# Where tile 3's first sum, three table loads, a weight split and a one-hot stand around the first group of a graph layer

### Which function is being tuned?

```python
xn = _layernorm(x)
# graph part: h = xn @ W.T; out[dst] += dinv[src]*dinv[dst]*h[src]; a*xn + (1-a)*(out + b)
# mix part: k, v normalized per head; kv = k^T v / N; gelu((q kv + xn) @ w1 + b1) @ w2 + b2 + xn
x = x + gnn(xn, edge_index, W, b, alpha) + mix(xn, ...)
# expert part, for each of 8 experts e: relu(bn(x @ W1[e])), relu(bn(h @ W2[e])), h @ Wo[e] + bo[e]
x = x + sum_e softmax(mean(xn2) @ Wr + br)[e] * y[e]      # xn2 = _layernorm(x)
```

### Which lines change?

On TensorE, `agg(3, 0)` goes from ahead of the attention's small products to behind `mlp(0)`, and `agg(4, 0)` from behind `project_mlp(3)` to ahead of it. On ScalarE two one-element activations load the function tables of Gelu and Sqrt ahead of their use, and `softmax(0)` goes ahead of `agg_low(4)`. On VectorE the split of expert 0's weights and the one-hot of tile 4's first half go between `agg_cut(0, 2)` and `add_agg(2)`, `add_agg(3)` goes ahead of `residual(0, 2)`, and `softmax(0)` ahead of `agg_add(1, 0)`. The evacuation of tile 2 goes one turn later. No arithmetic is changed.

```diff
--- before.py
+++ after.py
@@ -40,7 +40,7 @@
 WIN = 2304
 UNIT_TURNS = {8: (0, 0), 12: (0, 1), 15: (1, 0), 19: (1, 1), 22: (2, 0), 25: (2, 1)}
 HOT_TURNS = {4: (0, 0), 6: (0, 1), 9: (1, 0), 13: (1, 1), 16: (2, 0), 20: (2, 1), 23: (3, 0)}
-EVAC_TURNS = {13: 0, 20: 1, 26: 2}
+EVAC_TURNS = {13: 0, 20: 1, 27: 2}
 EARLY = 4
 ORDER_TURN, FLAG_TURN = 6, 10
 CHECK_TURN = 20
@@ -674,10 +674,10 @@
                 act.activation(aT[:, 0, :, :], MT.rearrange("p (c n) -> p c n", c=2), ACT.Copy)\
                     .then_inc(S["mt_hi"], 1)
 
-            for t in range(NT + 2):
+            for t in range(NT + 3):
                 if EARLY <= t < NT:
                     kv_high(t)
-                if t >= 2:
+                if 2 <= t < NT + 2:
                     kv_deviation(t - 2)
                 if t in EVAC_TURNS:
                     agg_low(EVAC_TURNS[t])
@@ -759,8 +759,13 @@
                 act.dma_start(wraw[:, e - 1, :, :, :], wffn_d[:, e, :, :, :]).then_inc(S[f"w_in{e}"], 16)
 
 
+            def load_table(function, at):
+
+                act.activation(lg2[:, 0, at:at + 1], epsc[:P, :], function)
+
             load_weights(1)
             load_weights(2)
+            load_table(ACT.Gelu, 0)
             agg_high(0, 2)
             for c in range(2):
                 act.wait_ge(S["g_ps"], c + 1)
@@ -768,6 +773,7 @@
             act.wait_ge(S["g_act"], 2)
             act.activation(gT[:, 0, :, :], t2[:, :, :], ACT.Copy).then_inc(S["g_hi"], 1)
             load_weights(3)
+            load_table(ACT.Sqrt, 1)
             agg_low(TG - 1)
             agg_high(0, 3)
             for t in range(TG):
@@ -781,8 +787,8 @@
             weights_high(1)
             expert_relu(0, 0, 0)
             expert_high(0, 0, 0)
+            softmax(0)
             agg_low(TG)
-            softmax(0)
             weights_high(2)
 
             def group(g, prepare, ahead):
@@ -1197,7 +1203,6 @@
             add_agg(0)
             agg_cut(0, 1)
             agg_own(0, 2, ags[:, 2, :])
-            weights_low(0)
             dve.wait_ge(S["wm_ps"], 1)
             dve.wait_ge(S["wm_hi"], 2)
             for c in range(2):
@@ -1322,6 +1327,8 @@
 
             add_agg(1)
             agg_cut(0, 2)
+            one_hot(TG, 0)
+            weights_low(0)
             add_agg(2)
             mlp(0)
             agg_sum(TG - 1, ags[:, TG - 1, :])
@@ -1330,10 +1337,9 @@
             agg_cut(0, 3)
             residual(0, 1)
             scales(0, 0)
+            add_agg(3)
             residual(0, 2)
             scales(0, 1)
-            add_agg(3)
-            one_hot(TG, 0)
             residual(0, 3)
             scales(0, 2)
             x2_cut(0, 0)
@@ -1579,7 +1585,6 @@
             pe.matmul(KS[:, 0:D], ones[:P, :], T["vsum"][:, :], start=True, stop=True).then_inc(S["kv_sum"], 1)
 
             agg_transpose(0, 0)
-            agg(TG - 1, 0)
             pe.wait_ge(S["kvs_sb"], 1)
             pe.wait_ge(S["col_in"], 16)
             for h in range(2):
@@ -1716,14 +1721,15 @@
 
 
             mlp(0)
+            agg(TG - 1, 0)
             project_agg(2)
             agg(TG - 1, 1)
             for t in range(3):
                 project_mlp(t)
             agg_transpose(0, 3)
             project_agg(3)
+            agg(TG, 0)
             project_mlp(3)
-            agg(TG, 0)
             for t in range(TG):
                 x2_transpose(0, t)
             layer1(0, 0)
```

### Where does the old version spend its time?

How to read it: one execution, slowest core, us unless ns; L and a number is a source line. 1 busy time by engine, 2 the same in 40 slices (tenths; PEclk the granted TensorE clock), 3 DMA queues, 4 the chain that set the end, 5 groups by cost and what they waited for, 6 DMA issues and landing times.

```text
span 793.5 us, 12655 instructions
## 1 busy us (share of the span) xinstructions
PE 715.3 (90%) x4190; PEld 604.7 (76%) x4190; DVE 504.8 (64%) x1059; ACT 430.1 (54%) x710; POOL 498.0 (63%) x493
## 2 busy tenths in 40 slices
PE   1677999677898979999899999999999999989896
PEld 1555777464676858888788888888899999989896
DVE  7988977674568546656566566665656556645544
ACT  2975433244565535654556545665555656656663
POOL 7116777777778877777777777777277767710000
PEclk9956999898899999999999999999999999999999
DMA  9738667578333353343543334433334444300000
GB/s 316 281 97 263 187 194 228 186 245 311 93 102 105 96 166 115 106 116 106 166 129 108 108 105 158 126 107 114 89 98 121 126 140 120 111 24 1 21 2 17
DMA packets 52481, 105.19 MB, mean 133 GB/s; under 512 B 13217, under 2 KB 29363, under 8 KB 52240
## 3 DMA queue, kind: packets, MB, share of 16 engines
q0 software_dynamic: 22608, 62.29, 26.9%
q1 hardware_dynamic: 28816, 36.79, 13.9%
q10 hardware_dynamic: 1008, 5.51, 1.8%
HBM read 88.21 MB, written 19.62 MB: 136 GB/s over the span
## 4 chain that ended last, share of the span: by engine, by line
POOL 41%; PE 33%; issue 15%; DVE 5%; DMA 4%; ACT 1%; POOLq 0%; ACTq 0%; SPq 0%; DVEq 0%
POOL G L501 40%; PE bank L1495 5%; PE bank L1658 3%; PE bank L1660 3%; PE bank L1659 3%; PE bank L1639 3%; PE bank L1640 3%; PE bank L1625 3%; PE bank L1645 3%; PE bank L1627 3%; PE bank L1626 3%; DMA G<-table_d,win 2%; DVE oneB L880 1%; DVE oneA L880 1%; POOL table_d L516 1%
## 5 line engine op out<-in xcount | busy, mean ns | idle before, releaser
L501 POOL DMA_INDIRECT G<-table_d,win x450 | 472.0, 1049 | 157.5 <-issue 134.7
L714 ACT ACTIVATE t<-bank,bnbi,bnsc 128x512 f32<-128x512 f32 (+2 forms) x224 | 155.9, 723 | 143.7 <-PE bank L1645 72.6
L1221 DVE TENSOR_TENSOR h<-t,h 128x1024 fp32r<-128x1024 f32 (+2 forms) x112 | 121.5, 1093 | 160.6 <-ACT h L724 160.4
L724 ACT ACTIVATE h<-t 128x1024 fp32r<-128x1024 f32 (+2 forms) x112 | 105.6, 950 | 56.4 <-PE bank L1660 56.0
L1495 PE MATMUL bank<-G,oh 128*128 128x512 f16 x450 | 114.2, 402 | 19.1 <-DMA G<-table_d,win 19.1
L1658 PE MATMUL bank<-whi,h 128*128 128x256 f32 (+1 forms) x400 | 114.2, 285 | 3.5 <-DVE acc L1318 3.5
L1659 PE MATMUL bank<-wlo,h 128*128 128x256 f32 (+1 forms) x400 | 112.9, 282 | 0.0
L1660 PE MATMUL bank<-whi,h 128*128 128x256 f32 (+1 forms) x400 | 112.8, 282 | 0.0
L1495 PEld LDWEIGHTS bank<-G,oh 128*128 128x128 f16 x450 | 59.8, 141 | 56.5 <-issue 22.6
L1625 PE MATMUL bank<-x2T,whi 128*128 128x512 f32 (+2 forms) x224 | 88.1, 393 | 0.9 <-DVE x2T L1238 0.9
L1627 PE MATMUL bank<-x2T,wlo 128*128 128x512 f32 (+2 forms) x224 | 82.7, 369 | 0.0
(11 more groups left out here) (240 smaller groups left out, 1186.9 us busy)
## 6 DMA issues: line engine op xcount, KB each, us to landing
G<-table_d,win POOLq DMA_INDIRECT x450, 2.8
xnT_d<-xT SPq DMA_DIRECT2D x25, 256.0 KB, 2.9
wraw<-wffn_in ACTq DMA_DIRECT2D x7, 768.0 KB, 8.0
gT<-xnT_d SPq DMA_DIRECT2D x4, 1024.0 KB, 5.9
xc_d<-x_in SPq DMA_DIRECT2D x1, 3200.0 KB, 16.7
bs<-xc_d SPq DMA_DIRECT2D x25, 128.0 KB, 2.3
bs<-self_d SPq DMA_DIRECT2D x25, 128.0 KB, 3.2
x_all<-x_in SPq DMA_DIRECT2D x3, 768.0 KB, 10.9
```

What stands on the lines that cost most here:

```text
L501: pool.indirect_dma_start(G[:, u, s, :], None, table_d, bass.IndirectOffsetOnAxis(ap=win[:, t, u * US + s, 0:1], axis=0),).then_inc(S[f"ga ...
L714: act.activation(buf[:, c, 0:n], banks[c][:, 0:n], ACT.Relu, bias=bnbi[:, l, e, c:c + 1], scale=bnsc[:, l, e, c:c + 1]).then_inc(S[name + ...
L724: act.activation(hi[:, 0, :, 0:n], buf[:, :, 0:n], ACT.Copy).then_inc(S[name + "_hi"], 1)
L1221: dve.tensor_tensor(hi[:, 1, :, 0:n], buf[:, :, 0:n], hi[:, 0, :, 0:n].bitcast(f32), ALU.subtract)\
```

### How fast was the old version?

| Engine | busy us | share of the span |
|---|---|---|
| TensorE (PE) | 715.3 | 90% |
| VectorE (DVE) | 504.8 | 64% |
| GpSimd (POOL) | 498.0 | 63% |
| ScalarE (ACT) | 430.1 | 54% |

### What was expected?

Gathers bound the kernel until about 492 us; tile 4's first starts some 4.8 us late, perhaps half a microsecond is given back, and some 4.5 us of longer waiting carries to the end: 802.3 us, range 798 to 806.

### What happened to the run time?

Change in run time: +0.53%.

The changed kernel takes 802.84 us (median of 20 runs, 798.49 to 806.75), the kernel before 797.67 us in the same sessions (20 runs). The medians lie 5.2 us apart. The measured ratio is 1.0053, with a 95% interval of 1.0037 to 1.0069; it is not the quotient of the two medians (1.0065), and it stands for 3.0 to 5.5 us. The kernel is slower, clear of the noise, but within 1%. The profiled execution took 802.45 us, with a span of 800.7 us. That of the kernel before, 795.22 us, is 2.45 us under its median, so the two traces lie further apart than the medians.

What follows compares the result with a forecast made beforehand.

Steps and rivals of the forecast that it cites:

- this mechanism: Tile 4's gathers write the half of G that tile 3's moved first sum reads, so they start some 4.8 us late.
- the gathers set the pace up to about 492 us: Until about 492 us TensorE waits for gathers, so time it saves before then ends as a longer wait.
- a late gather moves the end: Tile 4's late gather makes TensorE wait some 4.5 us longer for tile 5's first half, carried to the end.
- the MLP's products would end 2.1 us earlier: VectorE's matrix copy starts 2.07 us earlier; the MLP's products end near 166.7 us instead of 168.8.
- The handover to GpSimd: Tile 4's first gather: forecast near 168.9 us, from 166.7 plus 2.16 for the sum, with no handover term.
- 4.5 us of lag: TensorE's longer wait for tile 5's first half, carried to 492 us and to the end.
- its other side: The gathers make up the lag, disturbed less by weight loads, and the 2.07 us gained upstream stays: 796 us.
- The half microsecond: Later evacuation of tile 2: may give back half a microsecond of the gather's 4.8 us delay.
- the early table loads and the moved split shorten the stretch: Stretch of the MLP's products: both changes shorten it, but it has slack against the gathers; no size given.

### Why was the prediction right in its outcome and off in several terms?

**The main cause, forecast and shown.** GpSimd gathers edge rows into a buffer G of two halves, and a sum is the nine products in which TensorE reads one half. The kernel became slower because tile 3's first sum, moved behind the MLP's products, kept GpSimd from gathering tile 4 into the half of G that the sum reads. GpSimd stood still for 6.56 us, tile 4's gathers began at 171.13 instead of 164.07 us, and the kernel took 802.84 instead of 797.67 us. With that sum alone put back the changed kernel took 797.48 us; with that move alone made, the kernel before took 803.91 us. With the sum at a third place, behind the attention's first small products, where it ends in time, the kernel took 796.27 us. The prediction gave 802.3 us and this mechanism.

The Trainium skill, "DMA: Bandwidth & Descriptors", section "Anatomy of one DMA — SWDGE (gpsimd) path", says that DMA engines do not wait on semaphores: the wait is made by the engine that issues the transfer, before it dispatches. The trace agrees: the 6.56 us stand as idle time of GpSimd between two issues, and tile 4's gathers begin 7.06 us later.

**That the gathers set the pace up to about 492 us, and a late gather moves the end: right.** The lag was 7.06 us at tile 4's gathers and 5.61 us at the last wait of the middle part (497.38 against 491.77 us), and stayed: at the wait near the end it was 5.56 us (704.49 against 698.93). TensorE's order against it was worth nothing: with tile 4's first sum put back behind the last MLP product, the first expert's products started 1.41 us earlier and the kernel still took 803.9 us.

**That the MLP's products would end 2.1 us earlier: wrong.** They ended at 168.37 instead of 168.80 us, 0.43 us earlier, as they had begun (165.34 against 165.77 us). The copy of the attention's matrix did start 2.27 us earlier (157.26 against 159.53), but the products with that matrix, behind it, took longer. From their first start to the end of the last they went from 161.07 to 163.84 us before and from 158.78 to 163.42 after: 2.77 and 4.64 us. The first four of them in the kernel before:

```profile
161.07 1.13 PE L1596 MATMUL bank<-wsm,p_rT 128*128 128x256 f32 x4 [0.54 <-DVE p_rb L1196]
```

In the kernel after they took 2.08 us, from 158.78 us on. The granted clock says why; in the table of stretches it is the number behind POOL's count, first in the kernel before:

```profile
155.00:160.00 5.00, 5.00 (x21) 3.13 (x20) 2.76 (x10) 0.00 (x0) 3.81 (x4) 0.67 0.37 105
160.00:165.70 5.70, 4.34 (x29) 3.66 (x27) 5.36 (x13) 1.04 (x3) 4.40 (x4) 1.00 0.46 138
```

and in the kernel after:

```profile
155.00:160.00 5.00, 3.79 (x18) 3.16 (x17) 4.76 (x17) 0.38 (x1) 3.78 (x5) 0.58 0.29 87
160.00:165.30 5.30, 4.45 (x23) 3.81 (x21) 1.46 (x5) 0.66 (x2) 3.66 (x4) 0.75 0.52 152
```

In both kernels TensorE came out of an idle stretch (2.92 us before, 3.21 us after) and, there or soon behind it, ran at half clock (1.2 GHz) for some microseconds; what differs is the work on which these fell. Before, they fell on the sum: TensorE was at work with it from 154 to 158 us, at a granted clock of 0.50 up to 158 us, and its nine products took 4.05 us instead of the 2.16 they took in the kernel after. The matrix products behind it ran at the full clock. After, the sum was gone from there, TensorE stood idle for another 1.21 us, and the clock was at 0.50 from 156 to 162 us, for most of the time of the matrix products. So the sum gained 1.89 us and the matrix products lost 1.87. The prediction counted the first and not the second, and the sum began at 168.21 us and not at 166.7, 1.5 us later than forecast. The Trainium skill, "TensorE: Matmul & The Clock Gate", section "Part 1: The HAM clock gate", says that the throttled clock is the default and that activity releases it. The rows agree: behind the nine products the clock before was 1.00 from 160 us on, and after, without them, 0.75.

**The handover to GpSimd was left out.** The prediction let the gather start as the sum ends (168.9 us). It began 0.76 us after the end of the sum (170.37 to 171.13), and 0.75 us after it where the move was made alone (169.49 to 170.24). The 1.5 us by which the sum began late and these 0.76 us make the lag 7.06 us and not 4.8.

**Why the total came out near all the same.** The total of 802.3 us forecast (4.5 us of lag) lies close to the 802.84 us measured partly by luck: the lag began larger than forecast, and some of it was won back. From the start of tile 4's gathers to the last middle wait the kernel before took 327.70 us, the one after 326.25: 1.45 us were regained, which the prediction held possible only as its other side. Such a gain is not certain. In the kernel before with the move alone, and in the changed kernel with tile 4's first sum put back, the gathers of this part took 1.5 and 1.9 us less, too, yet the lag at that wait was 6.87 and 7.10 us, no smaller than at tile 4's first gather (6.17 and 7.02): in both, GpSimd waited 2.3 us for TensorE once more at about 324 us. Here it is with the move alone:

```profile
323.86 0.95 POOL L501 DMA_INDIRECT G<-table_d,win  x1 [2.33 <-PE bank L1495]
```

So it does not hold for every execution that GpSimd does not wait for TensorE up to 492 us. The half microsecond that the prediction expected back from the later evacuation of tile 2 did not appear (and 4.8 us less 0.5 would have been 4.3, not the 4.5 that it went on with): the sum over v ran at 150.18 us after and 150.22 before.

**That the early table loads and the moved split shorten the stretch: wrong in this kernel.** The Gelu began 0.53 us earlier (167.89 against 168.42 us), but VectorE then waited 1.88 us for the late sum before it could write tile 4's one-hot, and the weight split of 1.75 us came next (171.22 us):

```profile
170.48 0.83 DVE L1041 TENSOR_TENSOR oh<-iota_rep,dl 128x1152 f16<-128x1152 f16 x1 [1.88 <-PE bank L1501]
```

The cut of the Gelu's output began at 173.74 instead of 170.81 us. With the late sum put back, these moves left the kernel at 797.48 us beside 797.65 (ratio 0.9983, with an interval from 0.9965 to 1.0), which shows no sure gain.

### What carries over to other kernels?

A product that reads a gather's buffer has a deadline: the moment at which the gathering engine is ready to fill that buffer again. Up to it the product could be moved without loss (here from a start at 154 us to an end near 159 us: 796.27 us). Behind it, each microsecond went onto the start of the next gathers: with the move alone the sum began 0.88 us earlier than in the changed kernel, and tile 4's gathers 0.89 us earlier. Before a wait is taken out of one engine's list, look at which engine sets the pace in that stretch. Where it is the engine that gathers, with 0.30 us between one gather and the next, idle time on the busy-looking engine (TensorE, 90% here) is not the thing to save.

### What did the runs show of the hardware that was not expected?

Moving the sum away did not take the stretch at half clock with it: of 2.29 us gained at the start of the matrix products, 1.87 us went into running them longer. The gap alone does not settle it: with the sum right behind the first small products, the gap was the same 3.21 us and the sum ran slowly (3.65 us), but the clock was back at 1.00 from 159 us on, the matrix products took their first four matmuls in 1.03 us, and the MLP's products began at 164.63 us, 1.14 us earlier than before.

From tile 4's first gather up to the last middle wait the gathers took 253.4 to 253.9 us in the three kernels with the late sum, 255.3 us before and 255.1 us with the sum between its two places, though all were issued in the same order; what the late ones met less of, among weight loads, other transfers and the work of other engines, stays open.

The span of the profiled execution grew by 7.2 us, more than the lag of 5.56 us at the last gather: in the 6.1 us from the start of the sum that waits for it, TensorE's granted clock was 1.00 before and 0.72 after, and the nine products took 3.33 us instead of 2.16. That is one execution of each; the timed medians differ by 5.2 us.
